# Graph attention passes: how far the one-hot columns and the weighing run ahead of TensorE

### Which function is being tuned?

```python
def gat_conv(x, src, dst, edge_attr, W, ...):
    h = (x @ W).reshape(n, HEADS, C)
    alpha = leaky_relu(a_src[src] + a_dst[dst] + a_edge, 0.2)
    m = segment_max(alpha, dst, n)
    alpha = exp(alpha - m[dst])
    s = segment_sum(alpha, dst, n)
    alpha = alpha / (s[dst] + 1e-16)
    out = segment_sum(alpha[:, :, None] * h[src], dst, n)   # the weighted pass
    return out.reshape(n, H) + bias
```

### What was edited?

In the loop of VectorE, the columns of every group now wait for their own condition. Before, every second group waited until all groups but the two newest were finished, and the group behind it waited for nothing. Now the columns of group k wait until group k-4, which used the same slot, is finished. The weighing of a group follows the columns of the next group; before, it followed those of the one after. ScalarE, before a load for the turn's group q, waits for the spills of slot q alone, where it waited for those of all four slots.

```diff
                 def load_rows(i, q, tiles_done):
-                    for slot in range(4):
-                        hold(act, S(f"tile_out{slot}"), tiles_done(slot))
+                    hold(act, S(f"tile_out{q}"), tiles_done)
                     k = i * QUADS + q
...
                     for q in range(QUADS):
-                        load_rows(i, q, lambda slot: i * 16 + tiles_out(g, slot, 1 if slot <= q else 0))
+                        load_rows(i, q, i * 16 + tiles_out(g, q, 1))
                 for i in range(TQUADS // 4, TURNS):
                     for q in range(QUADS):
-                        load_rows(i, q, lambda slot: tiles_out(g, slot, (min(i * QUADS + q, TQUADS - 1) - slot) // 4 + 1))
+                        load_rows(i, q, tiles_out(g, q, (min(i * QUADS + q, TQUADS - 1) - q) // 4 + 1))
...
             def weighted_pass(n, m):
                 def heads(i, k, g):
-                    if g % 2 == 0:
-                        hold(dve, S("item_done"), i * RING + (m * ITEMS_RUN + g * GROUP + HALF))
+                    hold(dve, S("item_done"), i * RING + (m * ITEMS_RUN + g * GROUP + GROUP))
                     group_heads(k, g)
...
-                parts = [(heads, 0), (weigh, 2)]
+                parts = [(heads, 0), (weigh, 1)]
                 for g in range(QUADS):
                     group_step(0, g, parts, first=True)
                 with dve.Fori(1, TURNS) as i:
                     for g in range(QUADS):
                         group_step(i, g, parts)
-                for g in range(2):
-                    group_step(TURNS, g, parts[1:])
+                group_step(TURNS, 0, parts[1:])
                 passed(m)
```

### Where does the old version spend its time?

The page is one execution under the profiler, slowest core; times in us unless marked ns, Lnnn a source line. Parts: engine busy times, 40 slices in busy tenths (PEclk is TensorE's granted clock), DMA queues, the critical chain, the costliest instruction groups (busy, mean ns, idle before and its releaser), DMA issues.

```text
span 5842.1 us, 104832 instructions
## 1 busy us (share of the span) xinstructions
PE 3937.8 (67%) x26357; PEld 2998.3 (51%) x26358; DVE 3182.8 (54%) x7105; ACT 1046.0 (18%) x1928; POOL 2714.6 (46%) x2691
## 2 busy tenths in 40 slices
PE   0777769999889999999978561046665652066665
PEld 0666654555456666666755551035554551055554
DVE  4878871111166666666752895234444794344444
ACT  0334440001033333333321220000000220000001
POOL 2000000000056666665620677777772577777771
PEclk9999989999899999999987665556666665566656
DMA  3000000000111111111100555266773454456772
GB/s 52 23 0 0 0 0 1 12 1 1 47 43 46 46 46 46 47 47 46 48 23 26 106 108 165 58 173 173 192 195 93 92 107 113 126 156 189 194 190 60
DMA packets 514128, 451.25 MB, mean 77 GB/s; under 512 B 164803, under 2 KB 420291, under 8 KB 511334
## 3 DMA queue, kind: packets, MB, share of 16 engines
q0 software_dynamic: 86864, 172.48, 13.2%
q1 hardware_dynamic: 347958, 139.70, 9.3%
q10 hardware_dynamic: 79200, 137.73, 7.7%
HBM read 312.33 MB, written 137.31 MB: 77 GB/s over the span
## 4 chain that ended last, share of the span: by engine, by line
PE 44%; POOL 28%; issue 15%; DVE 5%; DMA 2%; ACT 2%; DVEq 2%; POOLq 0%; SPq 0%; ACTq 0%; PEldq 0%
POOL mem L525 25%; PE ps L729 8%; PE ps L719 7%; PE ps L893 6%; PE ps L911 3%; PE ps L876 3%; PE ps L867 3%; PE ps L918 3%; PE ps L929 2%; POOL gat L525 2%; PE ps L613 2%; PE ps L636 1%; PE ps L642 1%; DVE rings L1412 1%; PE ps L648 1%
## 5 line engine op out<-in xcount | busy, mean ns | idle before, releaser
L525 POOL DMA_INDIRECT mem<-tab,srcI x1616 | 1643.6, 1017 | 850.8 <-issue 488.0
L525 POOL DMA_INDIRECT rings<-tab,idx_ring x832 | 843.2, 1013 | 576.1 <-DVE idx_ring L1452 340.8
L687 PE MATMUL ps<-rings 128*128 128x128 f32 x3328 | 778.4, 407 | 442.5 <-DVE rings L1503 382.3
L687 PEld LDWEIGHTS ps<-rings 128*128 128x128 f32 x3328 | 667.5, 298 | 553.4 <-issue 553.3
L1488 DVE TENSOR_TENSOR rings<-iota,dloc 128x512 f32<-128x512 f32 x624 | 430.6, 691 | 659.3 <-PE ps L687 648.5
L525 POOL DMA_INDIRECT mem<-in_ea_rows,item_i x7 | 6.6, 944 | 1435.8 <-DVEq L1573 1434.0
L719 PE MATMUL ps<-rings,mem 128*128 128x128 bf16 x7488 | 498.0, 230 | 210.2 <-DVE rings L1412 145.5
L719 PEld LDWEIGHTS ps<-rings,mem 128*128 128x128 bf16 x7488 | 459.6, 103 | 248.6 <-DVE rings L1412 178.5
L1410 DVE TENSOR_SCALAR mem<-mem 128x1152 bf16<-128x1152 f16 x832 | 430.4, 517 | 132.7 <-PE ps L719 126.4
L729 PE MATMUL ps<-mem 128*128 128x512 fp8e4 (+1 forms) x2450 | 484.2, 360 | 24.7 <-ACT mem L1107 13.1
L893 PE MATMUL ps<-mem,rings 128*128 128x256 f32 x1664 | 399.0, 383 | 2.5 <-DVE mem L1631 2.5
(11 more groups left out here) (306 smaller groups left out, 5693.2 us busy)
## 6 DMA issues: line engine op xcount, KB each, us to landing
rows_d<-mem SPq DMA_DIRECT2D x404, 256.0 KB
rings<-rows_d ACTq DMA_DIRECT2D x376, 256.0 KB
mem<-tab,srcI POOLq DMA_INDIRECT x1616
mem<-in_ea10T SPq DMA_DIRECT2D x832, 5.0 KB
rings<-tab,idx_ring POOLq DMA_INDIRECT x832
rings<-rows_d ACTq DMA_DIRECT2D x160, 64.0 KB
run<-mem ACTq DMA_DIRECT2D x4, 1612.0 KB, 6.3
mem<-seg_d ACTq DMA_DIRECT2D x2, 3224.0 KB, 11.6
```

What stands on the lines that cost most here:

```text
L525: pool.indirect_dma_start(dst, None, table, bass.IndirectOffsetOnAxis(index, 0)).then_inc(S(sem), 16)
L687: return pe.matmul(ps[:, bass.ds(place, P)], hot[:, u * P:(u + 1) * P], rows[:, u * P:(u + 1) * P], start=False, stop=False, skip_group_ch ...
```

### How fast was the old version?

| what | us |
|---|---|
| median of 3 runs | 5854.93 (5849.28 to 5856.33) |
| the profiled execution | 5843.95 |
| its span | 5842.1 |
| TensorE busy (matmuls) | 3937.8 (67%) |
| VectorE busy | 3182.8 (54%) |
| GpSimd busy | 2714.6 (46%) |
| ScalarE busy | 1046.0 (18%) |
| first weighted pass: first and last weighing start | 3864.2 and 4459.6 |
| second weighted pass: last weighing starts | 5746.9 |

### Faster or slower?

The edit hardly moved the run time (+0.41%).

The changed kernel took 5878.14 us (median of 5 runs, 5869.18 to 5880.59) beside 5852.57 us of the kernel before (5849.28 to 5856.33): a ratio of 1.0041, interval 1.0026 to 1.0056. It is slower, by some 24 us. The profiled execution has a span of 5878.7 us, 36.6 us above that of before; the one before was among the fastest of its kernel and this one among the slowest, so differences between the two traces are somewhat larger than those of the medians.

The account below looks back on a forecast made before the run. The prediction took GpSimd's gathers to bound the passes' ends, leaving a gain only in the last seven groups: between 2.6 and 6.7 us, taken as 5, with nothing from the loads' waits. It forecast 5850 us, range 5842 to 5857.

Parts of the forecast that it names:

- GpSimd's gathers, not the loop, set the end: End of each attention pass: gathers, 5.2 us per group of four, set it; a faster loop then goes at their pace.
- what the tail gives: Last seven groups of each pass: closing two 1.68 us gaps between matmul runs wins 2.6 to 6.7 us in both passes, 5 taken.
- it doesn't wait for the pass: Attention passes: GpSimd gathers one tile each 1.31 us beside the pass, without waiting for it.
- the way to a slower kernel: First part of each pass: more loads at a time hold up gathers, TensorE gets less clock later; slower by over 0.2%: 0.07.
- gathers 1% slower: Over 800 us of passes, gathers slowed by more loads at a time would cost 8 us, giving 5863 us.
- The lower clock: Tail and the norm behind it: TensorE, emptier at the gathers' pace, is granted less clock; no separate size given.
- the loads' waits are worth nothing: Loads in the passes: the three removed waits for other tile slots were already met by earlier loads, so they win nothing.

### Why was the prediction wrong?

I had predicted 5850 us (5842 to 5857) and most likely no difference; it is slower by 0.41% (0.26 to 0.56%).

**The cause.** GpSimd's gathers, which bring the rows that the pass weighs, set the end of both passes, and a gather that starts while VectorE is inside a columns or weighing operation is held to about its end: it takes up to 1.46 us in place of 0.94. Before, VectorE mostly ran four such operations in a row, and such a run held 0.80 gathers. The change breaks these runs into pairs and single operations, 449 unbroken stretches in place of 237, and a pair holds 0.79 gathers. What the held gathers lost in the two passes went from 52.5 to 89.7 us, 37 us more, and 7.3 us came back at the passes' ends. (The two traces lie 36.6 us apart and the medians some 24; 5.4 us of the 36.6 lie outside the last gathers and the passes' ends.) With the changed kernel altered so that VectorE waits once for all it needs and then runs four operations without a stop, the gathers lost 44.3 us and the kernel took 5844.52 us beside 5856.75 us of the kernel before. With nothing altered in the changed kernel but the place of the row of numbers that the columns are compared with, PSUM in place of SBUF, no gather was held by the columns and it took 5835.89 us. The first of these also slows the loop a little, to 2.83 us a group; the second leaves every wait and load in the passes as it is, and so shows the cause by itself. Both are faster than the kernel before.

**Right: GpSimd's gathers, not the loop, set the end.** The chain of the changed kernel goes over the last gather in both passes, and a loop that needed 2.45 us a group instead of 2.90 (the first 160 groups of the first pass) gained nothing by its pace.

**Right in size by luck: what the tail gives.** I took 6.7 us as the most, for two gaps between the last groups' matmuls in each pass, and 5 us as likely. From the start of the last gather to the first operation behind the pass it was 28.1 and 28.4 us, and is 24.6 and 24.6 us: 7.3 us. But what sets this time is no longer the matmuls with their gaps closed. In both passes it is ScalarE, which issues the seven loads of the last groups one behind another (in the first pass in 10.0 us).

**Wrong: "it doesn't wait for the pass".** This step, said of GpSimd and its gathers, failed. I took the time of one gather, 1.31 us from start to start, as fixed and the gathers as free of what the pass does, so the change could only win. Over the same 1193 gathers it was 1.34 us ((1240.5 + 361.1) / 1193), the busy time of one 1040 ns in place of 1009. The gathers wait for no semaphore of the pass, but VectorE's operations hold them, and no wait shows that. It was to be seen in the trace of before: gathers took 0.94 us beside an idle VectorE and up to 1.46 us in the passes, and the mean of 1009 ns that I reckoned with already had it in.

**Half seen: the way to a slower kernel.** I gave "gathers 1% slower" 8 us and a chance of 0.07, and put them down to more loads at a time. The size was 37 us, about 3% on the busy time of the gathers in the attention layer, and the cause was another: the gathers that started with VectorE idle were held for 0.3 us per pass at most, however many loads ran. The lower clock that I named beside it is hardly there: in the tails the granted clock was 0.66 and 0.65 (before 0.63 and 0.57), and in the norm behind the first pass 0.65 (before 0.66), a stretch of 96.5 us in place of 94.4.

**Right: the loads' waits are worth nothing.** With only ScalarE's waits for the other slots taken out, the kernel took 5846.99 us beside 5844.48 us, a ratio of 0.9999 (0.999 to 1.0009).

**The tempting explanation, late rows.** The page of the changed kernel shows 662.1 us in which VectorE waits for loaded rows, where there were 33.9 us. That is real, and it is what splits VectorE's four operations, but it isn't itself the loss: the changed kernel with four operations behind one wait still waits 595.0 us for rows, and with the numbers in PSUM 600.4 us, and they took 0.9980 and 0.9963 of the time before. The kernel with the columns' wait alone changed, the weighing still two groups behind, waits less for rows (542.0 us) and was the slowest of all: 5891.01 us beside 5856.75 us, 1.0058.

**What is open.** That the lost time goes with the number of VectorE's unbroken stretches is counted in eight traces. In all of them a held gather ends 0.81 to 0.84 us behind the end of the operation that holds it, 0.13 us less than a whole gather of 0.94; whether its first 0.13 us need nothing that VectorE holds, or it is let go that much early, they don't tell. The kernel with the columns' wait alone changed is by the ratios some 10 us slower than the whole change (1.0058 against 1.0041, with intervals that overlap): its gathers lose 3 us more and its two tails are 3.5 us longer, and the rest isn't settled. Other VectorE work holds gathers outside the passes, before and after the change alike, and was not touched: 97 gathers started inside columns operations there and lost 30.7 us in the trace of before, and 97 lost 29.5 us in that of the changed kernel.

### What carries over to other kernels?

When GpSimd's transfers bound a stretch, a VectorE operation with both inputs in SBUF beside them can have a price that no wait names: compare the mean duration of a gather with its smallest, and look at what VectorE was doing when the long ones began. Keep such operations together in runs, with all waits ahead of the run, or put one of the inputs into PSUM. How little a run of four costs hangs here on the two durations, 1.21 us for two operations and 1.25 us from gather to gather; with others it has to be measured again. And when two engines end a stretch at the same time, a gain on one alone may show nothing: with the numbers in PSUM in the kernel before, the last gather of the first pass starts 18.5 us earlier, and the kernel took 5848.03 us beside 5844.48 us. It took the faster loop and the unheld gathers together to win 21 us.

### What did the runs show of the hardware?

- A gather that starts inside a VectorE operation with both inputs in SBUF is held to about the operation's end (up to 1.46 us in place of 0.94). One that starts first is not held, and hardly holds VectorE: the longest weighing in the trace of before took 0.749 us, with a median of 0.686 us, though gathers of 0.94 us ran all the time. The Trainium skill, page "SBUF — State Buffer", section "Who interferes with whom", says that a VectorE instruction with two SBUF inputs contends with a GpSimd instruction that reads SBUF. The holds here agree (0.30 us for each held gather, whose row numbers lie in SBUF). The page's section "Summary: rules for kernel authors" says that the second of the two to issue is blocked until the first finishes; that agrees for the gathers, less 0.13 us, and not for VectorE, whose weighing was at most 0.06 us longer.
- With one input in PSUM nothing is held: 213 gathers started in such columns operations, with 0.08 us or more of them left, and lost 0.2 us together. In the trace of before, and counted in the same way, 165 gathers started inside a TENSOR_REDUCE of 2.48 us and 90 inside a TENSOR_SCALAR that reads PSUM, and none of them was over 0.96 us.
- Two operations of VectorE at 1.21 us and gathers at 1.25 us lock to each other: after one hold the next gather falls on a boundary between operations. Of the 900 gathers in and just ahead of the passes, 232 start in the last 0.13 us of such an operation in the trace of before, 251 in the changed kernel with four operations behind one wait, and 70 in the changed kernel. This made the order of before cheap, 52.5 us for 832 operations.
